# Pair loads and pair stores move from SyncE's queue to ScalarE's queue in a masked attention kernel

### What is the reference?

```python
h = jnp.maximum(_layernorm(x, axis=-1), 0.0)            # x: (128, 128, 384) f32
q, k, v = (_heads(h @ W + b) for W, b in ((Wq, bq), (Wk, bk), (Wv, bv)))   # 6 heads of 64
scores = jnp.einsum('bhqd,bhkd->bhqk', q, k) / np.sqrt(64)
probs = softmax(scores + jnp.where(adj, 0.0, -9e15)[:, None], axis=-1)
ctx = jnp.einsum('bhqk,bhkd->bhqd', probs, v)           # merged to (128, 128, 384)
out = x + ctx @ Wf + bf
```

### What does the change do?

The issues of pair stores and pair loads leave SyncE's program and stand in ScalarE's, at the end of every even slot, behind that slot's exponentials. The load waits for the shift (in place of the normalised rows, which ScalarE itself wrote earlier in its program) and for the residual. The stores after the last slot stay on SyncE, as do the turns and the masks, and the loads ahead of the first slot.

```diff
@@ SyncE, slot(g)
                 if has(g + HT_AHEAD):
                     turn_h(g + HT_AHEAD)
-                if even and has(g - STORE_BEHIND):
-                    store(n - STORE_BEHIND // 2)
                 if even and has(g) and has(g + 4):
                     done(sp, s_mask, g + 1)
                     load_adj(n + 2)
                 if has(g - TURN_BEHIND):
                     turn_c(g - TURN_BEHIND)
-                if even and has(g) and has(g + 8):
-                    done(sp, s_h, g + 1)
-                    done(sp, s_resid, g + 1)
-                    load_x(n + 4)
                 if has(g - SPLIT_BEHIND):
                     turn_p(g - SPLIT_BEHIND)
@@ ScalarE
+            def store(n):
+                done(act, s_out, 2 * n + 1)
+                act.dma_start(out_pair[n], y_out[:, n % Y_RING, :, :]).then_inc(s_store[n % Y_RING], 16)
+
+            def load_x(n):
+                done(act, s_shift, 2 * n - 7)
+                done(act, s_resid, 2 * n - 7)
+                act.dma_start(x_in[:, n % X_RING, :, :], x_pair[n]).then_inc(s_x[n % X_RING], 16)
@@ ScalarE, slot(g)
                 if has(g):
                     exponentials(g)
+                if g % 2 == 0:
+                    if has(g - STORE_BEHIND):
+                        store(g // 2 - STORE_BEHIND // 2)
+                    if has(g + 8):
+                        load_x(g // 2 + 4)
```

### What did one profiled run look like?

The page is one execution under the profiler, slowest core; times in us unless marked ns, Lnnn a source line. Parts: engine busy times, 40 slices in busy tenths (PEclk is TensorE's granted clock), DMA queues, the critical chain, the costliest instruction groups (busy, mean ns, idle before and its releaser), DMA issues.

```text
span 938.0 us, 27969 instructions
## 1 busy us (share of the span) xinstructions
PE 914.5 (97%) x10436; PEld 701.4 (75%) x10436; DVE 845.5 (90%) x1824; ACT 630.2 (67%) x1546; POOL 640.5 (68%) x1031
## 2 busy tenths in 40 slices
PE   7789999999999999999999999999999999999997
PEld 6567777777777777777777777777777777777764
DVE  6899999999999999999999999999999999999885
ACT  4677676676676676676676676676676676676661
POOL 3587777777777777777677677677677677677641
DMA  5489998899899789889889999889888999898868
GB/s 180 72 145 172 165 160 191 157 176 184 167 165 183 159 176 182 170 164 180 174 148 197 171 164 176 180 154 187 168 169 178 177 150 189 158 181 176 157 102 194
DMA packets 458824, 157.11 MB, mean 167 GB/s; under 512 B 424337, under 2 KB 458641, under 8 KB 458689
## 3 DMA queue, kind: packets, MB, share of 16 engines
q1 hardware_dynamic: 457792, 155.12, 86.1%
q0 software_dynamic: 96, 0.20, 0.1%
q10 hardware_dynamic: 800, 0.00, 0.0%
HBM read 29.82 MB, written 25.17 MB: 59 GB/s over the span
## 4 chain that ended last, share of the span: by engine, by line
PE 91%; DVE 4%; DMA 1%; ACT 1%; issue 1%; SPq 1%; POOL 0%; DVEq 0%; POOLq 0%; ACTq 0%
PE ps_proj L238 76%; PE ps_scores L861 7%; PE ps_ctx L889 2%; PE ps_ctx L891 2%; PE ps_ctx L893 2%; DMA p_turned<-p_half 1%; PE ps_ctx L817 1%; ACT ps_scores L492 1%; DVE w_lo L571 1%; DVE qk_lo L619 1%; DVE p_half L645 0%; DMA c_turned<-h_half 0%; DVE masked L633 0%; DVE neg_max L639 0%; SPq L274 0%
## 5 line engine op out<-in xcount | busy, mean ns | idle before, releaser
L238 PE MATMUL ps_proj<-h_turned,w_hi 128*128 128x256 f16 x2298 | 383.4, 273 | 7.0 <-DVE qk_lo L619 4.1
L238 PE MATMUL ps_proj<-h_turned,w_lo 128*128 128x256 f16 x1149 | 313.2, 273 | 0.0
L477 ACT ACTIVATE qk_hi<-ps_proj,b_up 128x256 f16<-128x256 f32 x383 | 180.8, 474 | 112.5 <-PE ps_proj L238 112.5
L238 PEld LDWEIGHTS ps_proj<-h_turned,w_hi 128*128 128x128 f16 x2298 | 215.8, 98 | 32.5 <-issue 5.8
L492 ACT ACTIVATE ps_scores<-masked,neg_max 128x128 f32<-128x128 f32 x762 | 230.6, 359 | 1.1 <-DVE neg_max L639 0.9
L379 POOL CAST c_half<-context 128x384 f16<-128x384 f32 x124 | 63.6, 513 | 204.5 <-DVE context L663 204.5
L619 DVE SCALAR_TENSOR_TENSOR qk_lo<-ps_proj,b_up,qk_hi 128x256 f16<-128x256 f32 x383 | 182.4, 477 | 18.7 <-ACT qk_hi L477 17.2
L238 PE MATMUL ps_proj<-w_hi,c_turned 128*128 128x384 f16 x768 | 187.3, 326 | 1.3 <-DMA c_turned<-h_half 1.3
L238 PE MATMUL ps_proj<-w_hi,h_turned 128*128 128x384 f16 x756 | 185.0, 327 | 0.8 <-DVE qk_lo L619 0.8
L484 ACT ACTIVATE v_hi<-ps_proj 128x384 f16<-128x384 f32 x126 | 62.2, 494 | 158.3 <-PE ps_proj L238 158.3
L419 POOL TENSOR_TENSOR resid<-x_in,out_bias 128x384 f32<-128x384 f32 x128 | 127.9, 999 | 10.3
(11 more groups left out here) (93 smaller groups left out, 1605.1 us busy)
## 6 DMA issues: line engine op xcount, KB each, us to landing
x_in<-in_x_dram SPq DMA_DIRECT2D x63, 384.0 KB, 3.9
out_dram<-y_out SPq DMA_DIRECT2D x63, 384.0 KB, 3.3
p_turned<-p_half SPq DMA_TRANSPOSE x129, 4.6
adj_in<-in_adj_dram SPq DMA_DIRECT2D x64, 32.0 KB, 3.2
h_turned<-h_half SPq DMA_TRANSPOSE x126, 3.6
c_turned<-c_half SPq DMA_TRANSPOSE x124, 2.9
w_raw<-in_L_gnn_Wq_dram SPq DMA_DIRECT2D x1, 576.0 KB, 5.4
w_raw<-in_L_gnn_Wv_dram SPq DMA_DIRECT2D x1, 576.0 KB, 8.1
```

Source lines behind the costliest of these rows:

```text
L238: last = nc.tensor.matmul(o, w, m, start=start and i == 0, stop=stop and i == len(pairs) - 1)
L477: nc.scalar.activation(qk_hi[:, (k // 2) % 2, a, c, :], chunk_bank(k, c)[:, 0:PAIR], ACT.Identity, bias=b_up[:, a, c:c + 1]).then_inc(s_ch ...
```

### What were the times without the change?

| | before |
|---|---|
| time, median of 3 (lowest to highest) | 941.54 us (940.28 to 941.75) |
| the profiled execution's own time / its span | 939.82 / 938.0 us |
| TensorE matmuls (PE), busy | 914.5 us (97%) |
| VectorE (DVE), busy | 845.5 us (90%) |
| ScalarE (ACT), busy | 630.2 us (67%) |
| GpSimd (POOL), busy | 640.5 us (68%) |
| queue q1 (SyncE's), share of the 16 DMA engines | 86.1% |
| queue q10, share of the 16 DMA engines | 0.0% |

### What did the forecast say?

The prediction took TensorE to bound the steady part. Work on the path was about zero, so 941.5 plus about 1 us for odd collisions gave 942.5 us, within 938.5 to 960.

### What happened to the run time?

The kernel now needs 3.0% more time.

| | before | after |
|---|---|---|
| time, median (lowest to highest) | 941.54 us (940.28 to 942.12, 5 runs) | 969.43 us (966.07 to 973.96, 5 runs) |
| span of the profiled execution | 938.0 us | 971.8 us |
| matmuls (PE), busy | 914.5 us (97%) | 924.5 us (95%) |
| queue q1 (SyncE's) / q10 (ScalarE's), share of 16 DMA engines | 86.1% / 0.0% | 72.0% / 17.0% |

The ratio is 1.0297, with an interval of 1.0264 to 1.033: the change costs about 28 us. The profiled execution was the slowest of the five (973.96 us), so what is added up from its trace comes to more, 33.8 us.

What follows compares the result with a forecast made beforehand.

Steps and rivals of the forecast that it cites:

- TensorE bounds the steady part: Between 200 and 860 us no matmul waits; the change moves no TensorE work, so it takes next to nothing off the path.
- two issues add 1.09 us to ScalarE: Behind even slots' exponentials, 0.79 us of idle leaves a slip of about 0.3 us, absorbed by copies' 0.60 us waits.
- the load lands with 2.4 us of margin: Load issued at about 511.7 lands at 515.6; VectorE's statistics need it at 518.0, so margin shrinks from 6.0 us.
- on SyncE the turns move forward: Turns go 1.1 us earlier in each even slot, which nobody waits for; odd collisions add about 1 us in all.
- The way to a slower kernel: ScalarE issues take 1 us each or the load lands 3 us late; TensorE stands 0.3 us per pair, about 960 us.

### Why was the prediction wrong?

The forecast was 942.5 us, at most 960, and within 0.2% of before as the likeliest case; measured were 969.4 in place of 941.5 us.

Some words first. A turn is a transposing transfer in SyncE's queue; h, the probabilities p and the context c each need one in every slot. Samples go in pairs, an even slot and an odd one, 14.05 us a pair, and TensorE can begin the projections of a pair only when the odd slot's turn of h has landed. The load and the store of a pair are 384 KB each, once a pair.

**The main cause.** TensorE stands still because odd slots' turns of h land too late. The store and the load, moved to ScalarE's queue, start together with that turn in SyncE's queue. At the longest stall the turn took 10.4 us to land where it had 7.6 us. In the 660 us from 200 to 860 us there were 13 such stalls on the chain, 17.5 us in sum, each ended by the landing of a turn of h about 0.1 us earlier. Over the whole span of the profiled execution the idle time of the matmuls grew by 23.8 us and their busy time by 10.0 us, of which an estimated 9 us are the lower granted clock (a mean of 0.991 in place of 1.000). With the same queue and bytes but the store issued 5 us after the load, the kernel took 941.57 us against 941.62 before: the whole cost gone. With both transfers together but only the first 96 of 384 features moved, a quarter of their bytes, it took 941.33 us.

**The step that TensorE bounds the steady part, so that the change can only put something on the path.** Right: nothing got shorter, and the cost showed as waits of the matmuls.

**The step that two issues add 1.09 us to ScalarE, of which 0.3 us is not hidden.** Too pessimistic, and it put the issues too late. They were expected behind the exponentials, the load at 511.7; they ran at 509.17 and 509.65, while the copy and the exponentials ahead of them in ScalarE's program were still running, and the next copy started at 511.88 after 0.79 us of idle, as before. ScalarE lost nothing. It does lose time where the store has to wait for data of its own slot and useful work stands behind it: with both issues at the end of the odd slot it stood 1.49 us at the place shown in its trace, 69.2 us in 45 such waits from 200 to 860 us, and the kernel took 990.2 us.

**The step that the load lands with 2.4 us of margin.** Wrong, but not what cost the time. The margin was worked out with the 3.9 us of a load in an undisturbed queue. Loads took 5.8 us in the median, and VectorE waited for one 11 times, 12.3 us in all (before: once, 3.6 us). At the longest stall the load was issued 2 us earlier than expected and yet released VectorE only at 519.88, having taken 10.2 us. TensorE, though, waited for the turn of h that landed at 520.0, and no load stands on the chain between 200 and 860 us.

**The step that on SyncE the turns move forward, which nobody waits for, so that odd collisions cost about 1 us.** This is the step that failed. The prediction said itself that the turns share the DMA engines, and then gave a margin only to the load. The turns have deadlines too. Before the change the odd turn of h was issued at 511.38 and landed after 3.1 us, at 514.5, and TensorE started on it at 517.1: a margin of 2.6 us. Issued earlier, at 509.64 (1.7 us and not 1.1), it had more time, 7.6 us, but got 768 KB as company and took 10.4 us; 17 of 91 turns of h took 7.4 to 10.4 us, and the longest before had been 6.1. The term sized at 1 us measured 28.

**The way to a slower kernel that it named: issues of 1 us, or a load 3 us late, 960 us.** The direction of that sentence was right, its carrier and its size were not. No issue on ScalarE delayed the kernel, and what TensorE waited for was a turn.

On the sharing itself the Trainium skill, "DMA: Bandwidth & Descriptors", section "Issuing engines are not separate DMA queues", says that transfers issued by different engines run on the same 16 DMA engines and interleave, and that issuing from several of them only saves the issuer's time. By that rule the change had SyncE's time for two issues to win, 1.1 us a pair, and SyncE bounds nothing. The trace agrees as far as it goes: the two queues show 72.0% and 17.0% of the same 16 engines, nothing was won, and the price of the interleaving stands beside it. In the kernel before, SyncE's one queue had the engines busy for 86.1% of the span; there was little room to interleave in.

**Why two queues and not only the moment.** With store and load in SyncE's own queue right ahead of the same turn, the kernel took 946.9 us: turns of h landed within 6.6 us of their issue. The total of packet time points the same way only in part: 86.1% of 938.0 is 808 us before, 72.0% and 17.0% of 971.8 together 865 us after, and 89.9% of 943.9 is 849 us in that one-queue kernel, for the same bytes. Packets take longer in sum in both; only in two queues does one turn of h take 10 us. What happens inside the DMA engines was not tested.

**Each one alone.** Loads alone in ScalarE's queue cost 1.1 us, stores alone 13.9 us, there mostly by turns of p that took up to 10.7 us; both together cost 27.9. With the stores alone moved, the load on SyncE still went out about 1.6 us ahead of the store; with the loads alone moved the two were 2.9 us or more apart. The cost does not add up from parts: a turn late by less than its margin is free, and beyond it every microsecond is TensorE's.

### What carries over to other kernels?

Ahead of moving transfers to a second queue, list for every transfer that stays, too, when it is issued, how long it takes and when it is needed. What can be spent is the tightest margin and not a typical one: with the DMA engines at 86% it was 2.6 us at one odd turn of h in the kernel before, and 0.4 us at another, issued at 483.84 and landed at 488.6, which TensorE started on at 489.02. If a second queue is used, spread its transfers: two 384 KB transfers 5 us apart cost nothing where the same two together cost 28 us. An issue in ScalarE's program was free here where its semaphores were already there and queued work covered it, and cost 1.49 us of ScalarE where it had to wait.

### What did the runs show of the hardware that was not expected?

Bytes did not flow while the late turn was pending. Stretches after the change around the longest stall (us; busy of PE, PEld, DVE, ACT, POOL; granted clock, DMA share, GB/s; a share over 1 means that packets of the queues overlap):

```profile
509.60:512.00 2.40, 2.40 (x35) 2.01 (x34) 1.99 (x5) 1.61 (x7) 0.25 (x1) 1.00 1.17 237
512.00:514.40 2.40, 2.40 (x22) 1.96 (x20) 2.35 (x8) 1.89 (x5) 2.24 (x4) 1.00 1.56 158
514.60:516.20 1.60, 1.60 (x12) 0.98 (x10) 1.60 (x3) 1.31 (x4) 1.36 (x5) 1.00 0.17 8
...
518.00:520.00 2.00, 0.00 (x0) 0.00 (x0) 0.22 (x2) 0.35 (x1) 1.41 (x2) 0.88 1.24 106
```

From 512.0 to 514.4 the engines show packets 1.56 deep at 158 GB/s; from 514.6 to 516.2 they show next to nothing, 8 GB/s, while load and turn were both unfinished, and both landed only at about 520. Two other late turns show the like: 8 GB/s from 213.4 to 214.2 and 9 GB/s from 620.3 to 621.4, with a turn of 9.8 and one of 9.9 us pending. So this is not plainly a matter of the bytes' transfer time. What the queues waited for in that pause stays open.

The clock took a share. After the stall of 2.85 us the granted clock was 0.50, the lower level of 1.2 GHz, for the next 2.5 us, and a matmul of 256 columns took 0.42 us in place of 0.27. The stall of 2.35 us that ended at 624.90 was followed by the same:

```profile
520.10:522.60 2.50, 2.47 (x12) 1.75 (x13) 1.37 (x3) 0.36 (x1) 0.00 (x0) 0.50 1.04 221
...
625.50:628.90 3.40, 3.40 (x19) 2.36 (x17) 1.43 (x4) 1.42 (x3) 1.06 (x2) 0.52 0.84 174
```

So was the stall of 2.22 us that ended at 113.36 (0.52 from 113.4 to 116.9). After the stalls of 1.39 us at 549.74, of 1.97 us at 272.48 and of 2.53 us at 870.05 it stayed at 1.00. Two more stretches at the lower level, near 31 us and near 953 us, stand at the start and at the end of the span, behind other waits; in the kernel before the granted clock was 1.00 throughout.
